# Placing the loads of x2 to x4 and of the assignments behind the first gathers, and one_hot_assign behind the first lower part

### Which function is being tuned?

```python
def cond(x, subjects, weights, biases):          # x: 32 x 64 x 1024, weights: 32 x 64 x 64
    w, b = weights[subjects], biases[subjects]   # one matrix and one bias row for each of the 32 batches
    return jnp.einsum('bct,bcd->bdt', x, w) + jnp.transpose(b, (0, 2, 1))

def ffn(y, weight, bias, centroids, assignments):    # y as 2048 x 1024, weight 1024 x 1024, 64 centroids
    dots = softmax(y @ centroids.T / 0.1, axis=-1)
    hits = dots > 0.01
    query_sel = jnp.any(hits, axis=1)
    row_sel = jnp.any(hits, axis=0)[assignments]
    dense = y @ weight.T + bias
    return jnp.where(query_sel[:, None] & row_sel[None, :], dense, 0)

out = x + ffn(cond(x, ...), ...)
```

### What does the change do?

On ScalarE, the loads of x2, x3 and x4 move from ahead of the first computation to places between the four copies of the bias out of PSUM, and the load of the assignments moves behind the rounding of the centroids. On GpSimd, one_hot_assign moves behind the lower part of tile 0. What is computed is the same.

```diff
@@ gpsimd
-            pool.wait_ge(assign_loaded, 16)
-            pool.tensor_scalar(one_hot_assign[:, :], assign_i[:, :], number[:, 0:1], None, ALU.is_equal).then_inc(assign_ready, 1)
...
-            for i in range(0, 8, 2):
+            lower(pool, 0, y_lo_even)
+            pool.wait_ge(assign_loaded, 16)
+            pool.tensor_scalar(one_hot_assign[:, :], assign_i[:, :], number[:, 0:1], None, ALU.is_equal).then_inc(assign_ready, 1)
+            for i in range(2, 8, 2):
                 lower(pool, i, y_lo_even)
@@ scalar
             act.dma_start(cent_raw, centroids.rearrange("p c k -> p (c k)")).then_inc(cent_loaded, 16)
-            for i in range(2, X_BY_ACT):
-                load_x(act, i)
-            act.dma_start(assign_i[:, :], assignments[0, :].partition_broadcast(K)).then_inc(assign_loaded, 16)
...
             bias_from_psum(0)
+
+            load_x(act, 2)
             bias_from_psum(1)
+            load_x(act, 3)
             bias_from_psum(2)
             bias_from_psum(3)
+            load_x(act, 4)
             act.wait_ge(cent_loaded, 16)
             act.activation(cent_parts[:, :, 0, :], cent_raw.rearrange("p (c k) -> p c k", k=K), ACT.Copy).then_inc(cent_hi_ready, 1)
+            act.dma_start(assign_i[:, :], assignments[0, :].partition_broadcast(K)).then_inc(assign_loaded, 16)
             upper(0)
```

### What does the profiler show before the change?

One profiled execution on the slowest core, in us unless ns is written; L12 is line 12 of the kernel. 1 busy time (PEld: TensorE's weight loads), 2 busy tenths in 40 slices (PEclk: granted clock), 3 DMA queues, 4 the chain that ended last, 5 costly groups with the idle time before them and its releaser, 6 DMA issues.

```text
span 228.9 us, 3193 instructions
## 1 busy us (share of the span) xinstructions
PE 216.9 (95%) x1164; PEld 187.1 (82%) x1164; DVE 165.7 (72%) x224; ACT 65.5 (29%) x100; POOL 123.5 (54%) x91
## 2 busy tenths in 40 slices
PE   8399998999999999979999999999999999999992
PEld 7299997898888988877877888888888888888882
DVE  7138899998856809578279599958998578569573
ACT  0613477281003007034228222222222222222100
POOL 1053446330000000046885999989997997997405
PEclk9859999999999999999999999999999999999998
DMA  5999999300000000000201201686449148116613
GB/s 178 371 329 386 377 390 381 119 1 3 0 0 1 3 0 0 0 13 36 92 0 49 92 0 46 196 300 240 140 137 318 46 148 292 70 56 230 203 64 137
DMA packets 17182, 31.15 MB, mean 136 GB/s; under 512 B 4176, under 2 KB 4432, under 8 KB 17168
## 3 DMA queue, kind: packets, MB, share of 16 engines
q1 hardware_dynamic: 15552, 27.28, 34.6%
q10 hardware_dynamic: 1616, 3.69, 4.5%
HBM read 22.57 MB, written 8.39 MB: 135 GB/s over the span
## 4 chain that ended last, share of the span: by engine, by line
PE 82%; DVE 7%; issue 4%; ACT 2%; POOL 2%; DMA 1%; POOLq 1%; DVEq 0%; ACTq 0%
PE bank L1093 48%; PE bank L1078 19%; PE bank L1009 7%; PE ps_score_t L1028 4%; DVE y_all L725 3%; DVE y_lo L434 2%; PE ps_score L1104 2%; ACT y_hi L577 2%; DMA y_all<-x_dram 1%; PE ps_score L1039 1%; POOL y_lo L434 1%; DVE hits L737 1%; POOLq L106 1%; POOL y_all L553 1%; DVE B_lo L439 0%
## 5 line engine op out<-in xcount | busy, mean ns | idle before, releaser
L434 POOL TENSOR_TENSOR y_lo<-y_all,y_hi 128x1024 fp32r<-128x1024 f32 x7 | 16.7, 2381 | 69.9 <-ACT y_hi L577 69.9
L460 POOL TENSOR_TENSOR y_lo<-y_all,y_hi 128x512 fp32r<-128x512 f32 x32 | 45.9, 1438 | 10.7 <-ACT y_hi L667 10.5
L667 ACT ACTIVATE y_hi<-y_all 128x512 fp32r<-128x512 f32 x32 | 20.2, 632 | 63.3 <-PE bank L1093 59.8
L1093 PE MATMUL bank<-t_hi,y_hi 128*128 128x512 f32 x96 | 37.5, 390 | 0.0
L1093 PE MATMUL bank<-t_lo,y_hi 128*128 128x512 f32 x96 | 37.3, 389 | 0.0
L1093 PE MATMUL bank<-t_hi,y_lo 128*128 128x512 f32 x96 | 37.3, 389 | 0.0
L1009 PE MATMUL bank<-mix_w,y_all 128*128 128x128 f32 x256 | 33.5, 291 | 3.5 <-issue 3.5
L1009 PEld LDWEIGHTS bank<-mix_w,y_all 128*128 128x128 f32 x256 | 32.5, 206 | 4.1 <-issue 3.8
L577 ACT ACTIVATE y_hi<-y_all 128x1024 fp32r<-128x1024 f32 x16 | 16.7, 1057 | 45.3 <-DVE y_all L725 25.0
L1093 PE MATMUL bank<-B_hi,y_hi 128*128 128x512 f32 (+1 forms) x72 | 27.8, 387 | 0.0
L1093 PE MATMUL bank<-B_lo,y_hi 128*128 128x512 f32 (+1 forms) x72 | 27.6, 383 | 0.0
(11 more groups left out here) (112 smaller groups left out, 379.5 us busy)
## 6 DMA issues: line engine op xcount, KB each, us to landing
out_dram<-y_all SPq DMA_DIRECT2D x25, 256.0 KB, 2.9
y_all<-x_dram SPq DMA_DIRECT2D x11, 512.0 KB, 8.4
y_all<-x_dram SPq DMA_DIRECT2D x19, 256.0 KB, 3.2
b_raw<-ffn_w_dram SPq DMA_DIRECT2D x4, 1024.0 KB, 7.0
y_all<-x_dram ACTq DMA_DIRECT2D x4, 512.0 KB, 6.1
more<-x_dram SPq DMA_DIRECT2D x7, 256.0 KB, 4.0
x_parked<-x_dram SPq DMA_DIRECT2D x4, 256.0 KB, 4.6
mix_w<-x_dram SPq DMA_DIRECT2D x3, 256.0 KB, 2.5
```

The source lines that it names most:

```text
L434: eng.tensor_tensor(y_lo[i // 2 % 2][:, k, :, :], y_all[:, i, :, :], y_hi[i // 2 % 2][:, k, :, :].bitcast(F32), ALU.subtract).then_inc(sig ...
L460: pool.tensor_tensor(lo, left_source(product), hi.bitcast(F32), ALU.subtract).then_inc(left_lo, 1)
L667: act.activation(left_parts(product)[0], left_source(product), ACT.Copy).then_inc(left_hi, 1)
L1093: mm = pe.matmul(bank[:, columns], a[:, c, :], b[:, c, columns], start=(c == 0 and m == 0), stop=(c == HC - 1 and m == 2))
```

### How long did it take before?

| | before |
|---|---|
| time, median of 3 runs | 230.4 us (229.86 to 230.97) |
| the profiled execution's own time | 230.73 us |
| its span in the profile | 228.9 us |
| TensorE matmul busy | 216.9 us (95% of the span) |
| TensorE's part of the chain that ended last | 82% |
| VectorE, ScalarE, GpSimd busy | 165.7, 65.5, 123.5 us |
| mean granted TensorE clock | 0.983 |
| DMA | 31.15 MB |

### Faster or slower?

Run time went down by 0.99%.

| | before | after |
|---|---|---|
| time, median of 7 runs each | 230.62 us (229.86 to 230.97) | 228.23 us (227.53 to 229.10) |
| ratio to before | | 0.9901 (95% interval 0.9877 to 0.9924) |
| span of the profiled execution | 228.9 us | 226.0 us |
| first mix starts | 10.56 us | 7.84 us |
| VectorE adds the bias to tile 1 from | 17.08 us | 13.40 us |

The kernel is 2.4 us faster by the medians, and 2.9 us by the two profiled spans. It was forecast to be 4.2 us faster. All ratios and intervals here leave out the executions that took over 1.5% longer than the fastest one of the same kernel.

The account below looks back on a forecast made before the run. The prediction took the arrival of tile 0's gathers as the bound. An upper bound of about 6 us (3.5 plus 2.5 to 3) less 1.8 gave 4.2, so 230.4 - 4.2 = 226.2 us, range 224.2 to 229.8.

Parts of the forecast that it names:

- The mixes follow the bias matmuls without a gap, 3.5 us.: TensorE at tile 0: gathers land at about 7 us, so the mixes start almost without a gap; 3.5 us gained.
- The clock stays high, 2.5 to 3 us more.: TensorE's 64 matmuls: with the granted clock kept high they need about 7 us instead of 10.05.
- 64 matmuls are on the path.: TensorE: the 64 matmuls' gain of 2.5 to 3 us reaches the end through scores, VectorE and products.
- 1.8 us comes back.: Loss taken off the gain for dry DMA engines, late assignments, later B21 and x7, and GpSimd's waiting second lower part: 1.8 us.
- The DMA engines, which were to run dry for 2 us: DMA engines before x2 arrives: idle for about 2 us, part of the 1.8 us loss.
- B21 and x7 onward start 1.5 us later.: Loads of B21 and x7 onward: start 1.5 us later as one_hot_assign ends near 18 instead of 16.3; part of the loss.
- the way that the prediction gave for the other side: Late assignments make SyncE hold B21 and x7 until about 23 us; TensorE starves; about 231 us; slower by over 0.5%: 0.08.

### Why was the prediction right in its direction and too high in its size?

The kernel took 228.23 us against 230.62, a gain of 2.4 us (ratio 0.9901, 0.9877 to 0.9924), inside the forecast range of 224.2 to 229.8 us, though 4.2 us were expected. The cause is the one that was forecast: the loads that nobody wanted yet no longer share the DMA engines with the gathers that tile 0 waits for. The gathers of tiles 0 and 1 land 2.8 to 3.8 us after their issue instead of 5.8 to 7.1, and the first mix, TensorE's product of tile 0 with its gathered matrices, starts at 7.84 us instead of 10.56. With x2 to x4 put back to their old place, and all else of the change kept, it starts at 10.74 us and the kernel takes 231.48 us: nothing is gained. (Not all of these loads were issued ahead of the gathers, as the prediction has it: x4's came at 4.1 us, the first gather's at 3.89.) The Trainium skill, DMA: Bandwidth & Descriptors, section "Queues, rings and completion order", says that each DMA engine takes turns among the queues that have work for it, a packet at a time; the landing times agree.

The step that failed is the clock: it was to stay high and give 2.5 to 3 us, and gave about 1.0.

The moved load of the assignments is part of the cause too, which the prediction didn't see. With x2 to x4 late but the assignments still ahead of the gathers, the first mix starts at 9.91 us and the kernel takes 229.44 us (0.9933 to 0.9982 of before), half of the gain. And since the late assignments land at 14.2 us, one_hot_assign, GpSimd's work on them, must stand behind GpSimd's first lower part (what the rounding of tile 0 leaves): with it ahead, the kernel took 231.23 us in the median, and in its fastest execution TensorE stood still from 18 to 20 us.

The sum, step by step:

- *The mixes follow the bias matmuls without a gap, 3.5 us.* It was 2.7 us; a wait of 0.82 us remained, since tile 0's second gather landed at 7.8 us and not at 7.
- *The clock stays high, 2.5 to 3 us more.* This step failed. The granted clock was 0.50 from 7.8 to 11.3 us, so the first mix took 3.67 us. With more matmuls between the bias matmuls, which kept TensorE busy into the mix, the clock stayed at 1.00 and the first mix took 1.97 us or less, so 1.7 us remained lost. What the shorter low stretch did give is the rest of VectorE's lead where it adds the bias to tile 1: 3.68 - 2.72 = 0.96 us.
- *64 matmuls are on the path.* Only the first 32 are: VectorE takes tiles 2 and 3 after its first lower part, from 17.43 us on, when tile 2 has long been mixed.
- *1.8 us comes back.* In the profile 0.8 us came back (3.68 at tile 1, 2.9 at tile 4). 0.3 us of it came as forecast, by GpSimd's second lower part waiting behind one_hot_assign: it began 1.45 us after ScalarE began to round tile 2 (18.74 and 20.19 us), in the kernel before 1.13 us after, and VectorE's second lower part took 2.60 us instead of 2.30. The other 0.5 us came another way: VectorE reaches tile 1 1.80 us after tile 0 instead of 2.66, so its first lower part begins while GpSimd's is running, and takes 1.69 us instead of 1.23. VectorE's lower part takes 1.23 us when GpSimd is idle, and 2.60 us when it begins 1.51 us before GpSimd's lower part ends: it waits until GpSimd is through. The Trainium skill, SBUF — State Buffer, section "Who interferes with whom", says that a VectorE instruction with two SBUF inputs contends with a GpSimd instruction that reads SBUF, and that the first to issue blocks the other; the trace agrees (1.51 + 1.23 = 2.74 us against 2.60). The DMA engines, which were to run dry for 2 us, were half idle for about 0.5 us, near 7 us.
- *B21 and x7 onward start 1.5 us later.* They started 3.9 us later (20.25 against 16.36 us), since one_hot_assign began only at 16.40 us, behind GpSimd's first lower part, and took 3.82 us instead of 2.84 while VectorE's lower part ran until 17.50 us.

That makes 2.72 + 0.96 - 0.78 = 2.9 us, the difference of the two profiled spans; the profiled execution of the kernel after, at 227.74 us, is 0.5 us under its median. The gains were set 2.3 us too high (6.0 against 3.7 us) and the loss 1.0 us too high (1.8 against 0.8), so that the sum came as near as it did is in part luck.

Had the clock step come true, most of its gain would still have been lost. In the kernel before, a clock that stays high is worth little: 11 executions with a mean granted clock of 0.997 or more have a median of 230.5 us, 32 below 0.986 one of 230.7. In the kernel after, with three more matmuls that kept the clock high from the start of the first mix, VectorE was 0.93 us further ahead at tile 4, yet the span stayed at 226.0 us and the time was 227.74 us, with a ratio (0.9850 to 0.9914) whose interval overlaps the change's. The mix of tile 9 started at 35.28 us in the kernel after. With the clock kept it started at 35.24 us, having waited for its gathers, which SyncE had issued late because it waits, before it loads the weight block B21, for GpSimd to be done with one_hot_assign. So the way that the prediction gave for the other side, SyncE held back by the assignments, is real; it didn't turn the gain around, but it capped it: in the kernel after itself the last gather of tile 9 was issued at 26.6 us and landed 8.3 us later, 0.4 us ahead of the mix. With this wait and B21's load moved behind the gathers of tile 8 as well, two of four executions came to 226.1 and 226.7 us and two to 228.0 and 229.8, where the gathers of tile 2 were the next late thing in the one that was profiled. That the cap alone holds this kernel at 227.7 us is therefore likely and not fully shown. What made the executions of the kernel with one_hot_assign ahead of the first lower part spread over 4 us stays open.

### What carries over to other kernels?

When small transfers hold the first work, look at what is in flight when they are issued, not only at their own queue, and delay every load that isn't needed for the next stage, each of them: with the assignments left in place half of the gain was lost, with x2 to x4 left in place all of it. Before adding the price of a low clock to a forecast, see whether TensorE will have been busy right up to the work; a gap that shrinks doesn't have to save the clock (here from 3.55 to 0.82 us). And when a path is to become shorter by some microseconds, look for transfers that land less than that ahead of their use further on: here those of tile 9 capped the gain.

### What did the runs show of the hardware?

- The clock fell 2.3 us after TensorE's last matmul in the kernel before (7.0 to 9.3 us), but 0.8 us after it in the kernel after (7.0 to 7.8 us), just as work began again. With one_hot_assign ahead of the first lower part, and with B21's load moved behind tile 8, it fell at 8.7 and 8.8 us, 0.4 and 0.7 us into the first mix, though TensorE had waited only 1.25 and 1.14 us. In all four TensorE had done the four bias matmuls, with gaps between them, up to 7.0 us. With matmuls in those gaps the clock stayed at 1.00 into the mixes.
- While the assignments, one row of 4 KB copied to 64 partitions, were on their way with gathers in flight, the DMA engines were about full at 118 to 265 GB/s, where the windows around have 383 to 410. The stretch ends just ahead of their landing, in the kernel before (11 to 13 us, 118 to 181 GB/s, landing at 13.4), with x2 to x4 late alone (7 to 9 us, 171 to 214, landing near 9.5) and in the kernel after (12 to 14 us, 210 to 265, landing at 14.2). The assignments' own share in it wasn't measured by itself.
- GpSimd and VectorE each waited for the other's whole instruction: VectorE's lower part, 1.23 us alone, took 2.60 us when it began 1.51 us before the end of GpSimd's, and GpSimd's one_hot_assign, 2.84 us alone, took 3.82 us when VectorE's lower part ran in its first 1.1 us.
